# Routed experts of a two-layer Perceiver kernel: answers kept transposed and scattered once at the end, gate and up products in two banks each

### Which function is being tuned?

```python
x = x + cross_attention_0(layernorm(x), ctx)
x = x + rglru_3_layers(layernorm(x))
xn = layernorm(x)
aff = softmax(xn @ gate_w.T)                      # [batch, 64 tokens, 8 experts]
g, idx = top_k(aff.transpose(0, 2, 1), 16)        # 16 tokens for each batch and expert
xe = take(xn, idx)                                # [batch, 8, 16, 128]
h = silu(xe @ w_gate[e].T) * (xe @ w_up[e].T)     # 512 hidden features
ye = (h @ w_down[e].T) * g
x = x + scatter_add(zeros, idx, ye)
x = x + cross_attention_1(layernorm(x), ctx)
x = x + state_space(x)
# dense mixture, 2 of 8 experts; its router:
logits = (layernorm(x) * rn_g + rn_b) @ router_w.T + router_b
...
```

### What was edited?

The three tasks of the dense router's bias row (`rn`, `rb`, `rb_copy`) leave the list of the front, whose order is worked out anew with the same table of priorities; their operations move to the experts' turns 0, 4 and 5. The gate and up products alternate between two banks each. The answer's operands are swapped, so that an answer has the features on the partitions, and ScalarE lays all eight into one buffer, sorted by batch. The choices are turned by four transposes ahead of the first expert. Behind the last expert, eight transposes turn all answers, ScalarE and VectorE copy four each, and eight products, one for each batch, put them back to the tokens. GpSimd weights the choices in one operation instead of two, and clears no buffer for them.

```diff
-    add("rn", 0, 0, "DVE", 1.15, ("rest_in", 0, 0), ("neg_bias", 0, 0))
-    add("rb", 0, 0, "PE", 0.6, ("rn", 0, 0), ("y", LAYERS - 1, 0))
-    add("rb_copy", 0, 0, "DVE", 0.17, ("rb", 0, 0))
...
-        selg = early_kd[:, 0:E0 * P].rearrange("p (e t g c) -> p e t g c", t=TILES, g=2, c=CAP)
-        rn_b = early_kd[:, E0 * P:E0 * P + P]
-        yn = g[:, P:P + 2 * D].rearrange("p (k d) -> p k d", d=D)
+        selg = early_kd[:, 0:TE * CAP].rearrange("p (k c) -> p k c", c=CAP)
+        rn_b = sb("rn_b", [P, P])
...
-        selT = kT[:].rearrange("p u (e q) -> p (u e) q", q=P)
+        selT, yT = of(floor), kT[:].rearrange("p u (b e c) -> p (u b) e c", e=E0, c=CAP)
...
+        yb = [of(loga).rearrange("p (b d) -> p b d", d=D), of(h).rearrange("p (b d) -> p b d", d=D)]
...
-        bank_g, bank_u, bank_n = bank_c[0], bank_c[1], bank_y
-        put = [wide_x[:, 0, 0:D], wide_x[:, 1, 0:D], wide_w[:, 0, 0:D], wide_w[:, 1, 0:D]]
-        spread = [bank_g, bank_u]
+        bank_g, bank_u, bank_n, bank_t = [bank_c[0], bank_y[0]], [bank_c[1], bank_y[1]], bank_x, [bank_w, bank_f]
+        spread = [bank_g[0], bank_u[0]]
...
-                elif what == "rb":
-                    pe.wait_ge(rn_ready, 1)
-                    pe.wait_ge(chip.bias_in, 16 * (2 * TPH + 1))
-                    nc.tensor.matmul(bank_w[:, 2 * D:2 * D + E1], rn_b, chip.weight("router1"), start=True, stop=False)
-                    nc.tensor.matmul(bank_w[:, 2 * D:2 * D + E1], chip.ones[:], chip.rb_row[:], start=False, stop=True).then_inc(rb_ps, 1)
...
-            keep_warm(3, bank_f)
-
-            def turn_choices(k):
-
-                pe.wait_ge(selg_ready, 2)
-                for e in range(4 * k, 4 * k + 4):
-                    last = nc.tensor.transpose(bank_n[1][:, (e % 4) * P:(e % 4 + 1) * P], selg[:, e, :, :, :].rearrange("p t g c -> p (t g c)"),
-                                               chip.ident[:])
-                last.then_inc(selT_ps, 1)
+            pe.wait_ge(selg_ready, 1)
+            for t in range(TILES):
+                last = nc.tensor.transpose(bank_w[:, t * P:(t + 1) * P],
+                                           selg[:, t * E0:(t + 1) * E0, :].rearrange("p e c -> p (e c)"), chip.ident[:])
+            last.then_inc(selT_ps, 1)
 
             def answer(e):
 
                 pe.wait_ge(h0_ready, e + 1)
-                if e == 1:
-                    pe.wait_ge(selT_sb, 2)
-                elif e >= 2:
-                    pe.wait_ge(yn_sb, e - 1)
+                if e >= 2:
+                    pe.wait_ge(yT_sb, e - 1)
                 for n in range(M):
-                    last = nc.tensor.matmul(bank_n[e % 2][:, 0:D], h0[e % 2][:, n * COLS:(n + 1) * COLS],
-                                            chip.down0[:, e * M + n, :], start=(n == 0), stop=(n == M - 1))
-                last.then_inc(yn_ps, 1)
-
-            def put_back(e):
-
-                if e == 0:
-                    pe.wait_ge(selT_sb, 1)
-                elif e == 4:
-                    pe.wait_ge(selT_sb, 2)
-                pe.wait_ge(yn_sb, e + 1)
-                for t in range(TILES):
-                    strip = slice(32 * t, 32 * t + 32)
-                    last = nc.tensor.matmul(put[t], selT[strip, e, :], yn[strip, e % 2, :], start=(e == 0), stop=(e == E0 - 1))
-                last.then_inc(put_ps, 1)
+                    last = nc.tensor.matmul(bank_n[e % 2][:, 0:COLS], chip.down0[:, e * M + n, :],
+                                            h0[e % 2][:, n * COLS:(n + 1) * COLS], start=(n == 0), stop=(n == M - 1))
+                last.then_inc(yT_ps, 1)
 
             pe.wait_ge(chip.ffn0_in, 16 * 3)
             pe.wait_ge(xe_sa, 1)
             pe.wait_ge(xe_sd, 1)
             for e in range(E0):
+                if e >= 2:
+                    pe.wait_ge(h0_ready, e - 1)
                 tokens = xe[:, e, :, :].rearrange("p b c -> p (b c)")
-                for w, dst, free in ((chip.gate0, bank_g, silu_ready), (chip.up0, bank_u, h0_ready)):
-                    if e:
-                        pe.wait_ge(free, e)
+                for w, dst in ((chip.gate0, bank_g[e % 2]), (chip.up0, bank_u[e % 2])):
                     for n in range(M):
                         last = nc.tensor.matmul(dst[:, n * COLS:(n + 1) * COLS], w[:, e, n * P:(n + 1) * P], tokens,
                                                 start=True, stop=True)
                     last.then_inc(gu_ps, 1)
-                if e == 1:
-                    pe.wait_ge(selT_sb, 1)
-                if e < 2:
-                    turn_choices(e)
+                if e == 4:
+                    pe.wait_ge(rn_ready, 1)
+                    pe.wait_ge(chip.bias_in, 16 * (2 * TPH + 1))
+                    nc.tensor.matmul(bank_f[:, 0:E1], rn_b[:], chip.weight("router1"), start=True, stop=False)
+                    nc.tensor.matmul(bank_f[:, 0:E1], chip.ones[:], chip.rb_row[:], start=False, stop=True).then_inc(rb_ps, 1)
                 if e:
                     answer(e - 1)
-                if e >= 2:
-                    put_back(e - 2)
             answer(E0 - 1)
-            put_back(E0 - 2)
-            put_back(E0 - 1)
+
+            pe.wait_ge(yT_sb, E0)
+            pe.wait_ge(rb_done, 1)
+            for q in range(2):
+                for n in range(4):
+                    last = nc.tensor.transpose(bank_t[q][:, n * D:(n + 1) * D],
+                                               yT[:, 4 * q + n, :, :].rearrange("p e c -> p (e c)"), chip.ident[:])
+                last.then_inc(yb_ps, 1)
+            for u in both:
+                pe.wait_ge((yb_sa, yb_sd)[u], 1)
+                for t in tiles_of(u):
+                    for g in range(2):
+                        b = 2 * t + g
+                        last = nc.tensor.matmul(spread[u][S * g:S * g + S, (t - TPH * u) * D:(t - TPH * u + 1) * D],
+                                                selT[:, b * S:(b + 1) * S], yb[u][:, b - HB * u, :], start=True, stop=True)
+                last.then_inc(put_ps, 1)
...
+            act.wait_ge(selT_ps, 1)
+            nc.scalar.activation(selT, bank_w, ACT.Identity).then_inc(selT_sb, 1)
+
             def copy_answers(e):
-                act.wait_ge(yn_ps, e + 1)
-                if e >= 2:
-                    act.wait_ge(put_ps, e - 1)
-                nc.scalar.activation(yn[:, e % 2, :], bank_n[e % 2][:, 0:D], ACT.Identity).then_inc(yn_sb, 1)
+                act.wait_ge(yT_ps, e + 1)
+                nc.scalar.activation(yT[:, :, e, :], bank_n[e % 2][:, 0:COLS].rearrange("p (b c) -> p b c", c=CAP),
+                                     ACT.Identity).then_inc(yT_sb, 1)
 
             for e in range(E0):
                 act.wait_ge(gu_ps, 2 * e + 1)
                 if e >= 2:
                     act.wait_ge(h0_ready, e - 1)
-                nc.scalar.activation(silu[e % 2], bank_g[:], ACT.Silu).then_inc(silu_ready, 1)
-                if e < 2:
-                    act.wait_ge(selT_ps, e + 1)
-                    nc.scalar.activation(selT[:, 4 * e:4 * e + 4, :].rearrange("p e q -> p (e q)"), bank_n[1][:], ACT.Identity).then_inc(selT_sb, 1)
+                nc.scalar.activation(silu[e % 2], bank_g[e % 2][:], ACT.Silu).then_inc(silu_ready, 1)
                 if e:
                     copy_answers(e - 1)
             copy_answers(E0 - 1)
+            act.wait_ge(yb_ps, 1)
+            nc.scalar.activation(yb[0].rearrange("p b d -> p (b d)"), bank_t[0][:], ACT.Identity).then_inc(yb_sa, 1)
...
-            nc.gpsimd.memset(selg, 0.0)
...
-            for g in range(2):
-                half = slice(S * g, S * g + S)
-                nc.gpsimd.tensor_tensor(
-                    selg[half, :, :, g, :].rearrange("p e t c -> p t e c"), sel[half].rearrange("p (t e) c -> p t e c", e=E0),
-                    chip.aff[half, 0:TE].rearrange("p (t e) -> p t e", e=E0).unsqueeze(3).broadcast_to([S, TILES, E0, CAP]),
-                    ALU.mult).then_inc(selg_ready, 1)
-                pool.wait_ge(selg_ready, g + 1)
+            nc.gpsimd.tensor_tensor(selg, sel, chip.aff[:, 0:TE].unsqueeze(2).broadcast_to([P, TE, CAP]), ALU.mult).then_inc(selg_ready, 1)
...
-                elif what == "rn":
-                    dve.wait_ge(chip.w_in[2], 16)
-                    nc.vector.tensor_scalar(chip.rw[:], chip.weight("router1"), chip.weight("rn_g"), None, ALU.mult)
-                    nc.vector.tensor_scalar(rn_b, chip.ones[:], chip.weight("rn_b"), None, ALU.mult).then_inc(rn_ready, 1)
-                elif what == "rb_copy":
-                    dve.wait_ge(rb_ps, 1)
-                    nc.vector.tensor_copy(chip.rb[:], bank_w[:, 2 * D:2 * D + E1]).then_inc(rb_done, 1)
...
+                    nc.vector.tensor_scalar(chip.rw[:], chip.weight("router1"), chip.weight("rn_g"), None, ALU.mult)
+                    nc.vector.tensor_scalar(rn_b[:], chip.ones[:], chip.weight("rn_b"), None, ALU.mult).then_inc(rn_ready, 1)
...
-                    dve.wait_ge(yn_ps, e - 1)
```

(28 more changed lines are left out.)

### What does the profiler show before the change?

How to read it: one execution, slowest core, us unless ns; L and a number is a source line. 1 busy time by engine, 2 the same in 40 slices (tenths; PEclk the granted TensorE clock), 3 DMA queues, 4 the chain that set the end, 5 groups by cost and what they waited for, 6 DMA issues and landing times.

```text
span 222.7 us, 4303 instructions; the slowest of 8 cores (219.5 to 222.7 us)
## 1 busy us (share of the span) xinstructions
PE 200.2 (90%) x1564; PEld 145.1 (65%) x1564; DVE 139.3 (63%) x423; ACT 119.5 (54%) x315; POOL 36.8 (17%) x78
## 2 busy tenths in 40 slices
PE   6789889897998999996899999886899999999993
PEld 6444534343543699995333446664599999999993
DVE  1438888979767268832547667768888454743412
ACT  2251595959614152221259777752687545776450
POOL 8304000000020799400300000306100001000000
PEclk9999999999999999999699999999999999999999
DMA  6999999920000000000000000000000000000000
GB/s 138 255 330 338 331 321 343 327 114 0 3 1 0 1 3 0 3 0 0 3 1 0 3 3 1 3 0 0 0 3 0 4 1 0 3 24 3 0 0 24
DMA packets 2922, 14.39 MB, mean 65 GB/s; under 512 B 324, under 2 KB 1622, under 8 KB 2134
## 3 DMA queue, kind: packets, MB, share of 16 engines
q1 hardware_dynamic: 2486, 13.87, 19.2%
q10 hardware_dynamic: 416, 0.26, 0.7%
HBM read 13.86 MB, written 0.26 MB: 63 GB/s over the span
## 4 chain that ended last, share of the span: by engine, by line
PE 43%; DVE 4%; ACT 3%; issue 1%; POOL 0%; DVEq 0%
PE d_bk L1483 13%; PE d_bk L1346 4%; PE d_bk L1465 3%; PE d_bk L1466 3%; PE d_bk L1467 3%; PE d_bk L1336 3%; PE d_bk L1414 3%; PE d_bk L1299 2%; PE d_bk L1358 1%; PE d_bk L1330 1%; ACT d_probT L1512 1%; DVE d_probT L1642 1%; ACT d_prob L1505 1%; PE d_bk L1426 1%; PE d_bk L1397 1%
## 5 line engine op out<-in xcount | busy, mean ns | idle before, releaser
L1571 ACT ACTIVATE d_h<-d_bk,c_w 128x256 f32<-128x256 f32 x64 | 25.1, 475 | 17.4 <-PE d_bk L1467 17.4
L1483 PE MATMUL d_bk<-c_w,d_h 128*128 128x128 f32 x256 | 31.1, 275 | 0.0
L1483 PEld LDWEIGHTS d_bk<-c_w,d_h 128*128 128x128 f32 x256 | 30.0, 192 | 0.1
L504 PE MATMUL b_w<-b_warm 128*128 128x512 bf16 x118 | 29.9, 379 | 0.0
L1728 DVE SCALAR_TENSOR_TENSOR c_x<-d_bk,d_comb,c_x 128x128 f32<-128x128 f32 x32 | 9.8, 347 | 15.6 <-PE d_bk L1483 15.6
L1465 PE MATMUL d_bk<-d_fT_hi,c_w_hi 128*128 128x256 f32 x64 | 19.5, 304 | 0.0
L1505 ACT ACTIVATE d_prob<-d_bk,d_negtop 128x128 f32<-128x128 f32 x64 | 17.9, 384 | 2.0 <-PE d_bk L1346 1.6
L504 PEld LDWEIGHTS b_w<-b_warm 128*128 128x128 bf16 x118 | 11.5, 98 | 10.6 <-issue 0.3
L1466 PE MATMUL d_bk<-d_fT_lo,c_w_hi 128*128 128x256 f32 x64 | 17.9, 279 | 0.0
L1467 PE MATMUL d_bk<-d_fT_hi,c_w_lo 128*128 128x256 f32 x64 | 17.9, 279 | 0.0
L1636 DVE TENSOR_REDUCE d_negtop<-d_bk 128x4 f32<-128x512 f32 x16 | 10.6, 686 | 9.2 <-PE d_bk L1336 9.2
(11 more groups left out here) (278 smaller groups left out, 429.3 us busy)
## 6 DMA issues: line engine op xcount, KB each, us to landing
c_w<-ffn_w SPq DMA_DIRECT2D x2, 2048.0 KB, 20.6
c_gate<-ffn_gate SPq DMA_DIRECT2D x1, 2048.0 KB, 29.0
c_up<-ffn_up SPq DMA_DIRECT2D x1, 2048.0 KB, 34.4
c_down<-ffn_down SPq DMA_DIRECT2D x1, 2048.0 KB, 39.8
c_w<-pack SPq DMA_DIRECT2D x1, 1224.0 KB, 12.0
c_w<-pack SPq DMA_DIRECT2D x1, 594.0 KB, 9.9
c_ctx_t<-ctxT SPq DMA_DIRECT2D x2, 256.0 KB, 5.8
c_ctx_n<-ctx SPq DMA_DIRECT2D x1, 512.0 KB, 7.3
```

What stands on the lines that cost most here:

```text
L504: nc.tensor.matmul(bank_f, warm[:, 0:P], warm[:], start=True, stop=True)
L1483: last = nc.tensor.matmul(answer_bank(i, t), h[:, i % 2, m, t * P:(t + 1) * P], chip.w2[:, e * M + m, :], start=(m == 0), stop=(m == M - 1))
L1571: nc.scalar.activation(h[:, i % 2, m, :], pair(bank_h[m // 2])[:, m % 2, :], ACT.Gelu, bias=chip.weight("b1")[:, e * M + m:e * M + m + 1]) ...
```

### How fast was the old version?

| | us |
|---|---|
| time, median of 3 runs | 224.65 (224.39 to 226.26) |
| profiled execution | 224.4 |
| its span, slowest core (core 2) | 222.7 |
| spans of the 8 cores | 219.5 to 222.7 |
| TensorE busy | 200.2 (90%) |
| TensorE weight loads busy | 145.1 (65%) |
| VectorE busy | 139.3 (63%) |
| ScalarE busy | 119.5 (54%) |
| GpSimd busy | 36.8 (17%) |

### What was expected?

TensorE was taken to bound the routed experts: the last answer 3.6 us earlier, the end 1.4 us longer, net 2.2 us, plus 0.3 us from the front, together 2.5 us: 222.1 us, range 220.2 to 224.4.

### Did it help?

The edit cost 6.8% of the run time.

The changed kernel takes 240.49 us (237.95 to 241.18, median of 4 runs), beside 224.67 us (224.39 to 226.26) for the kernel before: a ratio of 1.068, with a 95% interval of 1.059 to 1.077, so 6.8% slower. The profiled execution takes 237.95 us, its longest span is 236.2 us. All six executions on record of the changed kernel had cores with a low mean TensorE clock (0.86 to 0.87), so the ratio has the low clock in it.

The account below looks back on a forecast made before the run.

Parts of the forecast that it names:

- TensorE bounds the experts: Routed experts, about 76 to 104.7 us: TensorE's weight loads follow without a hole, 3.31 us for one expert.
- the six put-backs inside the loop: Expert loop: six put-backs of answers to the tokens go, at 0.44 + 0.2 us each, saving 3.9 us.
- a forecast of 3.6: End of the expert loop: the last answer was to start about 3.6 us earlier.
- VectorE is late for some products: Expert loop: VectorE has less time for its preparations between products, so 0.7 us of waiting for it was counted.
- the bias row costs 0.45 us: Expert loop: it takes over the bias row from the front, which adds about 0.45 us.
- The end becomes 4.3 us long: From the last answer's loads to the tokens' last addition: 4.3 us instead of 2.85, thus 1.4 us more.
- The front gains 0.3 us: Front: it loses a 0.28 us VectorE operation with small companions and two short products, saving 0.3 us.
- Together 2.5 us less: Whole kernel: net 2.2 us from experts and end plus 0.3 us from the front, giving 222.1 us.
- The strongest way to the other side: Front: its newly ordered tasks change places on the full VectorE, costing 4 us, giving 226 us; no separate chance.

### Why was the prediction wrong: the work got shorter, and the clock went down?

The main cause of the outcome is TensorE's clock. Early in the expert stage the granted clock falls from full (2.4 GHz) to 0.81 of it, and on the measured chip it stays there for about 160 us, through a second layer that the change does not touch. In one and the same execution a core at full clock took 143.9 us from the first expert's products to the end, and a core at the low clock 162.5 us: 18.6 us, of which 15.7 are lost in the second layer. Since the metric is the slowest core, and one pair of cores at the low clock is enough, the kernel took 240.49 us instead of 224.67. In a second set with the long hold (perhaps on the same chip, as that of the first set is not recorded) it took 240.52 us beside 224.67 again; on a chip where the clock came back within 8 to 15 us, 224.93 us beside 225.45.

The Trainium skill describes this level: its page "TensorE: Matmul & The Clock Gate", Part 1, section "Seeing it yourself", has a peak-current limiter that takes a whole die to 13/16 of the clock once three of its cores run dense matmuls. The granted 0.81 agrees with it. The page says that the limiter takes the whole die, but in one traced execution cores 0 and 1 were granted 0.81 from 79.5 and 79.7 us on while cores 2 and 3 of the same die kept the full clock through the same products; the measurement decides, as far as traces without a common time can. The page also says that the limiter "holds it while the load lasts"; here the clock came back after about 160 us on one chip, in the middle of products as dense as before, and after 8 to 15 us, still in the experts, in another set, so the measurement decides against that part.

Point by point:

- *TensorE bounds the experts, 3.31 us each, and the six put-backs inside the loop are worth 0.64 us each.* Right at full clock. An expert's gate, up and answer products now take 2.67 us, and the last answer starts 21.6 us after the first gate product instead of 25.5: 3.9 us earlier, against a forecast of 3.6. With the six put-backs left out of the kernel before and nothing else changed, a chip on which that kernel's clock did not fall gave about 3 us (223.10 beside 226.29), not 3.8.
- *VectorE is late for some products, 0.7 us of waiting, and the bias row costs 0.45 us.* Right: TensorE came 0.42 and 0.21 us behind its pace in front of two answers, 0.6 us together, and the two bias products took 0.45 us (87.07 to 87.52 us on that core).
- *The end becomes 4.3 us long instead of 2.85.* Nearly right: 4.54 us, from 97.07 us to 101.61. So the experts and their end together gain 2.2 us, as was forecast.
- *The front gains 0.3 us.* Not confirmed: the gathering products start at 72.91 us instead of 73.75 on the core compared, but with only the order of the front changed the kernel's time did not move (ratios 1.0001 and 1.0003 on two chips), so the metric saw nothing of it.
- *Together 2.5 us less, 222.1 us.* On a core that keeps its clock the tokens are complete 3.1 us earlier, and the spans of the four such cores are 216.4 to 219.4 us, against 219.5 to 222.7 before. The sum was sound for them.
- *The step that failed* is one that the prediction never wrote down: every duration of the new kernel was taken from rows at full clock, as though the clock did not depend on what is run. So a fall of the clock stood in the sum at nothing, and the range had no room for it. The runs showed 18.6 us in its place, beside a sum of 2.5 us.
- *The strongest way to the other side was the new order of the front, 226 us.* Wrong rival: alone, on two chips, it changed nothing (225.85 us beside 225.45, 226.06 beside 226.29).

What in the change makes the clock fall is open on the measured chip. One theory is that the light put-backs among the dense products had kept the clock. On the chip with the short falls this is shown: the kernel before with nothing but six put-backs left out fell to 0.81 on all eight cores, 9.4 to 12.1 us after a core's first gate loads and so behind the place of the first missing put-back, while the changed kernel with pauses of about 0.5 us from the third expert on, and the kernel before with the new order of the front, kept the full clock through the experts in their profiled executions. On the measured chip the same theory can't be the whole account. There the fall came 5.5 us after core 6's first gate loads (5.1 to 6.4 us on the ten cores traced with the long hold), and the kernel before has its first put-back only 8.2 us after them, with products as dense until then. What differs between the kernels by the time of the fall is something else: the eight transposes that stood among the products of the first two experts and went ahead of them as four, the swapped operands of the first answer, the second banks, and the order of the front. None of these was run alone on a chip with the long hold.

The runs with pauses don't settle it. On a chip with the long hold, pauses from the third expert on did not help (245.43 us, low cores in all six executions): the clock had fallen by the end of the first pause, behind 4.5 us of products that the pauses had left in place. Pauses from the second expert on were tried only on a further chip, where 227.02 us and low cores in two of ten executions are near the kernel before (two of 19), but where the kernel without put-backs had no low cores either, and the changed kernel was not run.

### What carries over to other kernels?

Before a stage is packed denser on all eight cores at once, ask what its clock will be: here a stage that became 2.2 us shorter came with a TensorE clock that was low for 160 us, and the loss fell on stages that nobody touched. Look at the granted clock of every core and not at the mean, and take two or more chips before believing either result: the same program took the time of the kernel before on one, and 7% more in two other sets. Before a theory of what lowers the clock is tested with new kernels, compare the moment of the fall with the moment at which the two kernels first differ in what the theory names: here that alone showed that the first missing put-back comes too late.

### What did the runs show of the hardware that was not expected?

- The fall to 0.81 lasts about 160 us in the traces of two sets, and 8 to 15 us in those of a third, on another chip than the second, for the same program. On that chip the kernel before without six put-backs fell for 8 to 15 us too, so the length seems to go by chip and not by kernel.
- It shows on pairs of cores (0 and 1, 2 and 3, 4 and 5, 6 and 7): in three of the six executions of the first set cores 2 and 3 were at 0.86 to 0.87 while cores 0 and 1 of the same die stayed at 0.99 to 1.00.
- The kernel before is not safe from it: it had low cores in one of eight executions on one chip (247.55 us) and in two of 19 on another (237.75 and 241.24 us). On the chip with the short falls it may fall shortly too: 25 of 100 means of its cores 0 to 3 are 0.983 to 0.988 there, where a core of the changed kernel with 7.9 us at 0.81 had 0.985, against one of 76 on another chip. No trace was taken of such an execution.
- Cores of the kernel before with a mean clock of 0.966 or 0.967 took 224.5 to 224.9 us where those at 0.991 or 0.992 took 220.5 to 222.8 us (one chip, 19 executions). A traced core with 0.967 (the new order of the front alone, 224.4 us) had half the clock from 155 to 162 us, in the second layer, besides two shorter stretches earlier. Any core can be the slow one, so the time of all eight lies near 226.3 us in one execution and near 224.5 us in the next.
